# Second-phase products of a landmark-attention layer: three-part fp32r products against plain fp32 products on parts of the array

## The diff under test

The scores (SI), landmark scores (SIM) and aggregation (AT) are each computed as plain fp32 products, without high and low parts. A score product uses 64 of the 128 rows, two lie on the two halves and write to different PSUM banks; a landmark score product uses 32 rows and 64 output columns; an aggregation product uses all rows and 64 output columns, two lie side by side. The queries are copied once, half of them by ScalarE and half by VectorE, and so are the transposed probabilities. The low parts, their buffers and GpSimd's zeroing of M in each sequence go. The step tables of all engines are searched anew. Of the steps Q and TD the cut diff shows ScalarE's half; VectorE has the like for `g in range(2, 4)` and for `AT[:, 4:8]`.

```diff
                     elif kind == "SIM":
-                        for p in range(PAIRS):
-                            cols = slice((p % 2) * P, (p % 2) * P + P)
-                            mm = mm3(EB[p // 4][:, (p % 4) * P:(p % 4 + 1) * P], QLH[:, p // 2, cols], QLL[:, p // 2, cols],
-                                     KLH[:, p // 2, cols], KLL[:, p // 2, cols], True, True)
+                        for g in range(G):
+                            for i in range(4):
+                                r, at = slice(32 * i, 32 * i + 32), 64 * (i % 2)
+                                mm = nc.tensor.matmul(EB[i // 2][at:at + 64, g * LM:(g + 1) * LM], LMS[r, g, :],
+                                                      LMS[r, G + g, :], start=True, stop=True)
...
                     elif kind == "SI":
...
                         for g in range(G):
-                            q = (g, slice(s * P, (s + 1) * P))
-                            mm = mm3(SBANK[:, s * 1024 + g * 256:s * 1024 + (g + 1) * 256], QH[:, q[0], q[1]],
-                                     QL[:, q[0], q[1]], KLH[:, g, :], KLL[:, g, :], True, True)
+                            for q in range(2):
+                                r, at = slice(64 * q, 64 * q + 64), s * 1024 + (q * G + g) * P
+                                mm = nc.tensor.matmul(SBANK[:, at:at + P], Q[r, g, s * P:(s + 1) * P],
+                                                      KL[r, g, q * P:(q + 1) * P], start=True, stop=True)
...
                     elif kind == "AT":
...
                             for q in range(2):
                                 p = 2 * g + q
-                                mm = mm3(w[:, k * 256:(k + 1) * 256], MH[:, p, :], ML[:, p, :], ATH[:, p, :],
-                                         ATL[:, p, :], q == 0, q == 1)
+                                mm = nc.tensor.matmul(w[64 * q:64 * q + 64, k * 256:(k + 1) * 256], M[:, p, :],
+                                                      AT[:, q * G + g, :], start=True, stop=True)
...
                     elif kind == "Q":
-                        for k in range(2):
-                            g = 2 * half + k
-                            nc.scalar.activation(QH[:, g, :], SBANK[:, half * 512 + k * 256:half * 512 + (k + 1) * 256],
-                                                 ACT.Identity, bias=BIAS[:, g:g + 1]).then_inc(q_hi, 1)
+                        for g in range(2):
+                            ins = nc.scalar.activation(Q[:, g, :], SBANK[:, g * 256:(g + 1) * 256], ACT.Identity,
+                                                       bias=BIAS[:, g:g + 1])
+                        ins.then_inc(q_act, 1)
...
                     elif kind == "TD":
-                        nc.scalar.copy(ATH[:, 4 * half:4 * half + 4, s * P:(s + 1) * P],
-                                       w.rearrange("p (k m) -> p k m", k=4)).then_inc(c_hi, 1)
+                        nc.scalar.copy(AT[:, 0:4, s * P:(s + 1) * P], w.rearrange("p (k m) -> p k m", k=4)).then_inc(c_act, 1)
```

More of the change, by code:

```diff
@@ L70 @@
[L70 to L74, removed]
@@ L80 @@
-FF6.0 FF6.1 PJ7.0 PJ7.1 K0.0 K0.1 TU7.0 TU7.1 FF7.0 FF7.1 K0.2 K0.3
+V0.0 V0.1 LM V0.2 LMT V0.3 V0.4 SIM S0.0 S0.1 S0.2 V0.5 V0.6 S0.3 PINV0 V0.7 PINV1 ET0.0 S1.0 S1.1 ET0.1 PINV2 S1.2
+S1.3 ET0.2 AV0.0 AV0.1 ET0.3 PINV3 K1.0 K1.1 AV0.2 K1.2 K1.3 AV0.3 S2.0 ET1.0 S2.1 PINV4 ET1.1 S2.2 S2.3 PINV5 AV1.0
+ET1.2 AV1.1 ET1.3 PINV6 AV1.2 YT0 ET2.0 S3.0 ET2.1 AV1.3 S3.1 K2.0 K2.1 S3.2 K2.2 S3.3 K2.3 PINV7 ET2.2 S4.0 AV2.0
+AV2.1 ET2.3 PINV8 AV2.2 YT1 ET3.0 AV2.3 S4.1 S4.2 S4.3 ET3.1 PINV9 ET3.2 AV3.0 AV3.1 V1.0 V1.1 V1.2 V1.3 AV3.2 ET3.3
@@ new lines @@
+PINV10 S5.0 S5.1 YT2 V1.4 K3.0 V1.5 PINV11 ET4.0 AV3.3 V1.6 ET4.1 S5.2 PINV12 AV4.0 ET4.2 K3.1 K3.2 S5.3 K3.3 V1.7
+PINV13 ET4.3 AV4.1 AV4.2 YT3 PINV14 S6.0 S6.1 AV4.3 ET5.0 ET5.1 PINV15 S6.2 AV5.0 ET5.2 ET5.3 AV5.1 PINV16 YT4 S6.3
+AV5.2 AV5.3 PINV17 S7.0 ET6.0 S7.1 PINV18 S7.2 ET6.1 S7.3 PINV19 AV6.0 ET6.2 ET6.3 PINV20 AV6.1 AV6.2 YT5 Q0.0 AV6.3
+ET7.0 ET7.1 Q0.1 ET7.2 AV7.0 PINV21 SI0.0 AV7.1 ET7.3 PINV22 SI0.1 Q1.0 AV7.2 AV7.3 YT6 PINV23 Q1.1 TR0.0.0 PINV24
+YT7 TR0.0.1 TR0.1.0 TR0.1.1 MFIN SI1.0 AT0.0 AT0.1 SI1.1 PJ0.0 PJ0.1 Q2.0 TR1.0.0 TR1.0.1 Q2.1 TR1.1.0 TR1.1.1 TU0.0
@@ new lines @@
+TU0.1 SI2.0 AT1.0 AT1.1 FF0.0 SI2.1 FF0.1 PJ1.0 PJ1.1 Q3.0 Q3.1 TR2.0.0 TR2.0.1 TR2.1.0 TR2.1.1 TU1.0 SI3.0 TU1.1
+SI3.1 AT2.0 FF1.0 FF1.1 AT2.1 Q4.0 Q4.1 PJ2.0 PJ2.1 TR3.0.0 TR3.0.1 TR3.1.0 TR3.1.1 SI4.0 AT3.0 SI4.1 TU2.0 AT3.1
+TU2.1 FF2.0 FF2.1 PJ3.0 PJ3.1 Q5.0 Q5.1 TU3.0 TR4.0.0 SI5.0 TR4.0.1 TR4.1.0 TR4.1.1 TU3.1 FF3.0 AT4.0 AT4.1 SI5.1
+FF3.1 PJ4.0 PJ4.1 Q6.0 Q6.1 TR5.0.0 TR5.0.1 TR5.1.0 TR5.1.1 TU4.0 TU4.1 SI6.0 AT5.0 AT5.1 FF4.0 FF4.1 SI6.1 PJ5.0
+PJ5.1 TR6.0.0 TR6.0.1 Q7.0 Q7.1 TR6.1.0 TR6.1.1 TU5.0 TU5.1 SI7.0 AT6.0 AT6.1 FF5.0 SI7.1 FF5.1 PJ6.0 PJ6.1 TU6.0
@@ L81 @@
+TR7.0.0 TR7.0.1 TR7.1.0 TR7.1.1 TU6.1 FF6.0 AT7.0 AT7.1 FF6.1 PJ7.0 PJ7.1 K0.0 K0.1 TU7.0 TU7.1 FF7.0 FF7.1 K0.2 K0.3
 """)
 ACT_STEPS = steps("""
[L83 to L86, removed]
@@ L97 @@
-TD7.0.0 TD7.0.1 TD7.1.0 XN6.0 XN6.1 TD7.1.1 RO6.0 RO6.1 QZ6.0 ON5.0 QZ6.1 AD7.0 ON5.1 AD7.1 SC6.0 SC6.1 XT5 XT6
-XT7 ON6.0 XN7.0 K0.0 XN7.1 RO7.0 K0.1 ON6.1 RO7.1 QZ7.0 QZ7.1 SC7.0 SC7.1 K0.2 K0.3 ON7.0 ON7.1
+V0.0 XSB LM V0.1 V0.2 LMT V0.3 V0.4 SIM V0.5 KL V0.6 PINV0 EXP0.0 EXP0.1 V0.7 EXP0.2 EXP0.3 PINV1 ET0.0 ET0.1 ET0.2
+ET0.3 EXP1.0 K1.0 EXP1.1 K1.1 EXP1.2 EXP1.3 K1.2 K1.3 ET1.0 YC0 PINV4 ET1.1 PINV5 ET1.2 ET1.3 EXP2.0 EXP2.1 ET2.0
+EXP2.2 YC1 ET2.1 EXP2.3 K2.0 K2.1 K2.2 EXP3.0 K2.3 EXP3.1 ET2.2 ET2.3 EXP3.2 EXP3.3 ET3.0 PINV8 YC2 ET3.1 ET3.2 PINV9
@@ new lines @@
+EXP4.0 V1.0 V1.1 EXP4.1 V1.2 V1.3 ET3.3 V1.4 K3.0 EXP4.2 V1.5 ET4.0 YC3 V1.6 ET4.1 ET4.2 EXP4.3 K3.1 K3.2 K3.3 PINV12
+EXP5.0 V1.7 PINV13 ET4.3 EXP5.1 EXP5.2 EXP5.3 YC4 ET5.0 ET5.1 ET5.2 ET5.3 PINV16 YC5 EXP6.0 EXP6.1 PINV17 EXP6.2
+EXP6.3 ET6.0 ET6.1 ET6.2 EXP7.0 EXP7.1 ET6.3 PINV20 ET7.0 ET7.1 YC6 EXP7.2 EXP7.3 Q0.0 ET7.2 PINV21 ET7.3 EX0.0 EX0.1
+XT0 YC7 Q1.0 TD0.0.0 PINV24 MFIN TD0.1.0 AD0.0 AD0.1 EX1.0 EX1.1 XN0.0 TD1.0.0 XN0.1 RO0.0 Q2.0 RO0.1 TD1.1.0 QZ0.0
+QZ0.1 XT1 AD1.0 AD1.1 SC0.0 EX2.0 SC0.1 EX2.1 XN1.0 Q3.0 XN1.1 RO1.0 TD2.0.0 RO1.1 TD2.1.0 QZ1.0 ON0.0 QZ1.1 ON0.1
@@ new lines @@
+AD2.0 SC1.0 XT2 AD2.1 SC1.1 EX3.0 EX3.1 Q4.0 ON1.0 ON1.1 TD3.0.0 TD3.1.0 XN2.0 XN2.1 AD3.0 RO2.0 RO2.1 QZ2.0 AD3.1
+QZ2.1 SC2.0 EX4.0 SC2.1 EX4.1 XN3.0 XN3.1 RO3.0 Q5.0 QZ3.0 TD4.0.0 RO3.1 ON2.0 TD4.1.0 QZ3.1 ON2.1 AD4.0 AD4.1 SC3.0
+EX5.0 SC3.1 XT3 XT4 XT5 EX5.1 XN4.0 Q6.0 XN4.1 RO4.0 TD5.0.0 RO4.1 TD5.1.0 QZ4.0 QZ4.1 ON3.0 ON3.1 AD5.0 AD5.1 EX6.0
+SC4.0 SC4.1 EX6.1 TD6.0.0 XN5.0 XN5.1 Q7.0 RO5.0 RO5.1 TD6.1.0 QZ5.0 QZ5.1 ON4.0 AD6.0 AD6.1 ON4.1 SC5.0 EX7.0 SC5.1
+EX7.1 XT6 XT7 XN6.0 RO6.0 XN6.1 QZ6.0 ON5.0 TD7.0.0 RO6.1 TD7.1.0 ON5.1 QZ6.1 SC6.0 AD7.0 AD7.1 SC6.1 ON6.0 ON6.1
@@ L99 @@
+K0.0 XN7.0 XN7.1 K0.1 RO7.0 RO7.1 QZ7.0 QZ7.1 SC7.0 SC7.1 K0.2 K0.3 ON7.0 ON7.1
 """)
 DVE_STEPS = steps("""
[L101 to L104, removed]
@@ L115 @@
-YA6.0 YA6.1 TD7.0.0 TD7.0.1 AM6.0 AM6.1 TD7.1.0 TD7.1.1 ZS5.1 XT5 XT6 AD7.0 AD7.1 XT7 ZS6.0 YA7.0 YA7.1 ZS6.1
-AM7.0 K0.0 AM7.1 K0.1 ZS7.0 K0.2 ZS7.1 K0.3
+XSB V0.0 V0.1 V0.2 LMT V0.3 V0.4 SIM V0.5 M0.0 M0.1 M0.2 M0.3 MAX0 V0.6 V0.7 PINV1 ET0.0 ET0.1 M1.0 PINV2 M1.1 ET0.2
+M1.2 M1.3 MAX1 ET0.3 PINV3 K1.0 K1.1 K1.2 K1.3 ET1.0 YC0 M2.0 ET1.1 M2.1 M2.2 PINV5 M2.3 MAX2 ET1.2 ET1.3 YT0 ET2.0
+ET2.1 M3.0 K2.0 M3.1 YC1 M3.2 K2.1 M3.3 MAX3 PINV6 K2.2 K2.3 PINV7 ET2.2 ET2.3 YT1 M4.0 ET3.0 M4.1 M4.2 ET3.1 YC2
@@ new lines @@
+PINV9 ET3.2 M4.3 MAX4 V1.0 V1.1 V1.2 V1.3 ET3.3 M5.0 YT2 V1.4 PINV10 K3.0 V1.5 PINV11 YC3 ET4.0 V1.6 ET4.1 ET4.2 M5.1
+K3.1 M5.2 M5.3 K3.2 MAX5 K3.3 V1.7 PINV13 YT3 ET4.3 PINV14 M6.0 M6.1 YC4 ET5.0 ET5.1 PINV15 M6.2 ET5.2 ET5.3 M6.3
+MAX6 YC5 YT4 PINV17 M7.0 M7.1 PINV18 M7.2 ET6.0 ET6.1 PINV19 M7.3 MAX7 ET6.2 YT5 ET6.3 ET7.0 ET7.1 YC6 Q0.1 ET7.2
+PINV21 SH0.0 ET7.3 PINV22 SH0.1 SU0.0 SU0.1 PINV23 YT6 YC7 Q1.1 YT7 XT0 TD0.0.1 TD0.1.1 MFIN SH1.0 AD0.0 AD0.1 SH1.1
+SU1.0 YA0.0 YA0.1 SU1.1 AM0.0 TD1.0.1 AM0.1 Q2.1 TD1.1.1 XT1 SH2.0 AD1.0 AD1.1 SH2.1 SU2.0 ZS0.0 YA1.0 YA1.1 SU2.1
@@ new lines @@
+AM1.0 AM1.1 Q3.1 TD2.0.1 TD2.1.1 ZS0.1 SH3.0 SH3.1 AD2.0 AD2.1 XT2 SU3.0 ZS1.0 ZS1.1 SU3.1 Q4.1 YA2.0 YA2.1 TD3.0.1
+TD3.1.1 AM2.0 AM2.1 AD3.0 SH4.0 AD3.1 SH4.1 SU4.0 YA3.0 XT3 YA3.1 AM3.0 SU4.1 ZS2.0 Q5.1 AM3.1 ZS2.1 TD4.0.1 TD4.1.1
+SH5.0 AD4.0 AD4.1 SH5.1 SU5.0 YA4.0 ZS3.0 YA4.1 SU5.1 AM4.0 AM4.1 Q6.1 TD5.0.1 ZS3.1 TD5.1.1 SH6.0 AD5.0 AD5.1 SU6.0
+SH6.1 YA5.0 ZS4.0 YA5.1 SU6.1 AM5.0 AM5.1 TD6.0.1 Q7.1 TD6.1.1 ZS4.1 SH7.0 AD6.0 AD6.1 SH7.1 SU7.0 YA6.0 ZS5.0 YA6.1
+AM6.0 SU7.1 ZS5.1 AM6.1 TD7.0.1 TD7.1.1 XT4 XT5 AD7.0 AD7.1 XT6 ZS6.0 ZS6.1 YA7.0 YA7.1 XT7 K0.0 AM7.0 AM7.1 K0.1
@@ L117 @@
+ZS7.0 K0.2 ZS7.1 K0.3
 """)
 POOL_STEPS = steps("""
[L119 to L122, removed]
@@ L123 @@
-RE6.0 RE6.1 ZR6.0 YR7.0 YR7.1 ZR6.1 XT5 XT6 XT7 RE7.0 RE7.1 ZR7.0 ZR7.1
+NO0.0 NO0.1 XT0 BI0.0 BI0.1 NO1.0 YR0.0 YR0.1 NO1.1 BI1.0 BI1.1 RE0.0 RE0.1 NO2.0 YR1.0 YR1.1 NO2.1 ZR0.0 ZR0.1 BI2.0
```

(169 more changed lines are left out.)

37 lines of the change are left out of this document (2 added, 35 removed).

## The program it belongs to

```python
qkv = hidden_states @ Wqkv + bqkv
q, k, v = jnp.split(qkv, 3, axis=-1)              # then to heads; q is scaled
q_l = q.reshape(b, h, m, l, dh).mean(axis=3)      # landmarks: means of 32 tokens
k_l = k.reshape(b, h, m, l, dh).mean(axis=3)
attn1 = softmax(einsum('bhid,bhjd->bhij', q, k_l))     # scores, second phase (step SI)
attn2 = softmax(einsum('bhid,bhjd->bhij', q_l, k_l))   # landmark scores (step SIM)
attn3 = softmax(einsum('bhid,bhjd->bhij', q_l, k))     # first phase (step S)
attn2_inv = _moore_penrose_pinv(attn2, 6)              # steps PINV
out = attn1 @ (attn2_inv @ (attn3 @ v))                # outermost product: aggregation (step AT)
out = out.transpose(0, 2, 1, 3).reshape(b, n, d) @ Wout + bout
x = _layernorm(x + out)
x = _layernorm(x + int8_ffn(x, rhs))
```

## Baseline

| what | value |
|---|---|
| time, median of 3 runs | 3055.35 us (3053.57 to 3058.96) |
| profiled execution | 3051.62 us, span 3049.8 us |
| TensorE (PE) busy | 2888.1 us, 95% |
| VectorE (DVE) busy | 2224.5 us, 73% |
| ScalarE (ACT) busy | 1654.8 us, 54% |
| GpSimd (POOL) busy | 1179.1 us, 39% |
| 240 to 365 us, a second phase: PE / DVE / ACT / POOL busy of 125 us | 119.98 / 113.29 / 75.83 / 88.78 us |
| longest sum of TensorE waits for one releaser (FFN transpose for ScalarE) | 67.5 us |
| granted TensorE clock, mean | 0.981 |

### Its profile

How to read it: one execution, slowest core, us unless ns; L and a number is a source line. 1 busy time by engine, 2 the same in 40 slices (tenths; PEclk the granted TensorE clock), 3 DMA queues, 4 the chain that set the end, 5 groups by cost and what they waited for, 6 DMA issues and landing times.

```text
span 3049.8 us, 68652 instructions
## 1 busy us (share of the span) xinstructions
PE 2888.1 (95%) x25737; PEld 2571.9 (84%) x25808; DVE 2224.5 (73%) x4201; ACT 1654.8 (54%) x2957; POOL 1179.1 (39%) x1650
## 2 busy tenths in 40 slices
PE   6999989999899999999999999999999999899997
PEld 5898878988789888898878988899878988789985
DVE  6658966699556995568956798557985579755786
ACT  4545655456544664445655466544665456644565
POOL 5005840068300683006830178201781027800276
PEclk8999999999999999999999999999999999999998
DMA  5012210112101121011210112102221012200011
GB/s 191 2 37 66 80 57 2 57 55 75 53 2 64 56 73 47 2 64 60 70 47 2 64 63 70 44 2 67 67 66 40 29 50 67 85 10 29 29 53 46
DMA packets 84404, 155.74 MB, mean 51 GB/s; under 512 B 8256, under 2 KB 41024, under 8 KB 79680
## 3 DMA queue, kind: packets, MB, share of 16 engines
q1 hardware_dynamic: 81936, 150.76, 14.7%
q10 hardware_dynamic: 2096, 0.14, 0.0%
HBM read 112.33 MB, written 38.54 MB: 49 GB/s over the span
## 4 chain that ended last, share of the span: by engine, by line
issue 56%; POOL 23%; PE 18%; DVE 1%; ACT 1%; POOLq 1%; DMA 0%; ACTq 0%; DVEq 0%
POOL PR L491 4%; POOL ZB L499 4%; POOL XR L487 4%; POOL RSTD L467 3%; POOL ZB L500 3%; PE WORK L524 2%; PE WORK L525 2%; PE WORK L526 2%; PE SBANK L524 2%; PE SBANK L526 2%; PE SBANK L525 2%; PE EB L756 1%; POOL XL L457 1%; POOL NMR L468 1%; POOL RSTD L465 1%
## 5 line engine op out<-in xcount | busy, mean ns | idle before, releaser
L491 POOL TENSOR_TENSOR PR<-PR,SM 128x1024 f32<-128x1024 f32 x128 | 242.8, 1908 | 1546.4 <-DVE SM L1124 1546.4
L524 PE MATMUL WORK<-WSH,XH 128*128 128x256 f32 x1024 | 295.0, 288 | 3.5 <-issue 3.5
L524 PE MATMUL SBANK<-XH,WQH 128*128 128x256 f32 x1024 | 298.3, 291 | 0.0
L525 PE MATMUL WORK<-WSL,XH 128*128 128x256 f32 x1024 | 290.6, 284 | 0.0
L526 PE MATMUL WORK<-WSH,XL 128*128 128x256 f32 x1024 | 290.5, 284 | 0.0
L526 PE MATMUL SBANK<-XH,WQL 128*128 128x256 f32 x1024 | 289.3, 282 | 0.0
L525 PE MATMUL SBANK<-XL,WQH 128*128 128x256 f32 x1024 | 289.2, 282 | 0.0
L874 ACT CAST ETB<-WORK 128x512 fp32r<-128x512 f32 x256 | 147.7, 587 | 236.2 <-PE WORK L634 207.1
L994 DVE SCALAR_TENSOR_TENSOR KT<-WORK,BIAS,KT 64x512 fp32r<-64x512 f32 x256 | 192.0, 750 | 107.5 <-ACT KT L798 104.0
L798 ACT ACTIVATE KT<-WORK,BIAS 64x512 fp32r<-64x512 f32 x256 | 175.0, 683 | 175.9 <-PE WORK L526 172.5
L1083 DVE TENSOR_TENSOR ETB<-WORK,ETB 128x512 fp32r<-128x512 f32 x256 | 174.2, 688 | 124.0 <-ACT ETB L874 122.1
(11 more groups left out here) (178 smaller groups left out, 9049.1 us busy)
## 6 DMA issues: line engine op xcount, KB each, us to landing
XRAW<-in_turned_dram SPq DMA_DIRECT2D x64, 512.0 KB, 4.1
XR<-_attn_hidden_states_dram SPq DMA_DIRECT2D x128, 256.0 KB, 2.7
out_dram<-ZB SPq DMA_DIRECT2D x128, 256.0 KB, 2.1
WSH<-wo_split SPq DMA_DIRECT2D x8, 1024.0 KB, 4.9
WSL<-wo_split SPq DMA_DIRECT2D x8, 1024.0 KB, 8.2
WSH<-wv_split SPq DMA_DIRECT2D x7, 1024.0 KB, 4.9
WSL<-wv_split SPq DMA_DIRECT2D x7, 1024.0 KB, 6.9
QRHS<-q_kept SPq DMA_DIRECT2D x8, 512.0 KB, 5.1
```

Of the source, the lines that this page charges most:

```text
L491: nc.gpsimd.tensor_tensor(pr, pr, SM[:, s, :].rearrange("p (h a) -> p h a", a=1).to_broadcast([P, HEADS, LM]), ALU.mult).then_inc(b_norm, 1)
L524: nc.tensor.matmul(out_ap, lh, rh, start=start, stop=False)
L525: nc.tensor.matmul(out_ap, lh, rl, start=False, stop=False)
```

## On the chip

The kernel now needs 5.5% less time.

The changed kernel takes 2886.09 us, median of 4 runs (2884.37 to 2887.51), against 3054.46 us for the kernel before beside it (4 runs, 3053.27 to 3058.96). The ratio is 0.9446, 95% interval 0.943 to 0.9462: 168 us faster.

What follows compares the result with a forecast made beforehand. TensorE, busy for 95% of the span, was taken to set the time. Score and aggregation steps save 108 us, landmark scores some 10, nearer waits take 5 back: 113 us off 3055, so 2942 us, range 2895 to 3025.

Steps and rivals of the forecast that it cites:

- The main cause: Score and aggregation products: TensorE sets the time, its queue shortens as two plain fp32 products run at once; 108 us saved.
- The rival of the forecast: Score and aggregation steps: only opposite quarters overlap, each step takes 1.84 us plus 0.1, about 3173 us; slower: chance 0.16.
- The size of a step: Score and aggregation steps on TensorE: 0.92 us each plus perhaps 0.1 for changing over, for 1.44; 0.42 saved, times 256.
- The landmark scores: Landmark score products on TensorE: the change to them gives some 10 us.
- that takes waits off, not path: Copies of queries and probabilities: VectorE and ScalarE lose about half of them, which shortens waits only; no gain counted.
- nearer waits: TensorE's waits: its shorter queue brings other waits nearer, 5 us taken back from the gain.

## Review

### Why the prediction was wrong in size and right in kind

The forecast was 2942 us, 113 us faster, between 2895 and 3025; measured were 2886 us, 168 faster. TensorE's busy time was to fall by 118 us (108 for the scores and the aggregation, 10 for the landmark scores) and fell by 121; its idle time was to grow by 5 us and fell by 45. Nearly all of the miss is idle time.

**The main cause, forecast right.** The kernel is faster because TensorE is its longest queue and the scores and the aggregation now cost it less: a plain fp32 product alone costs 3.6 times as much per column as one of the three fp32r products (0.43 for 0.12 us at 256 columns), but it stands for three, and two of them run at once on two halves of the array. With both products of each pair put on the same half, a score step took 1.98 us for 1.09 and an aggregation step that stands alone 1.88 for 1.02, and the kernel 3100 us, which is 46 more than before. The rival of the forecast, that halves sharing rows or columns do not overlap, would have made the kernel slower than before in this way (it said 3173), and it fell.

**The size of a step, forecast right.** 0.92 us and 0.1 for changing over, 1.02 in all, was the estimate. Measured were 1.09 us for a score step (0.9 and 0.2), 0.94 for an aggregation step beside another and 1.02 for one alone, for 1.44 before. 256 steps give 106 us, against 108. Luck had a part in it: the forecast took the price of plain fp32 from the durations of single instructions (273 beside 294 ns), which are not what a product costs. By the starts one alone costs 0.22 us for 128 columns and 0.43 for 256, which came out near its 0.23 and 0.46.

**The landmark scores, mis-sized.** The forecast put "some 10 us" without a working; changed alone on the old kernel they gave 30 us. TensorE's wait for the high and low parts (1.24 us a sequence) comes to 10 us by itself, though half of it moved to the next step when they were changed alone. The 24 products of 128 columns ran 0.11 us apart, almost as dear as products of 256: 2.73 us a sequence, for 0.62 now, which is 17 us. Some 10 more came with TensorE's clock, which in the profile before fell to the lower of its two levels for 6.8 to 10.2 us in three of the eight first phases, at this wait, and with the landmark scores changed did not.

**The step that failed: "that takes waits off, not path".** The forecast gave the lighter VectorE and ScalarE nothing and took 5 us back for nearer waits; and it had no term at all for the new step tables. TensorE was idle for 162 of 3050 us before and for 117 of 2884 after; some 10 of the 45 us between them are the wait of the landmark scores. That idle time was there to be won or to grow, and the forecast left it nearly as it was. With the new products, the old tables and copies of queries and probabilities as heavy as before the kernel took 2978.5 us, 77 us less than before, with the feed-forward transposes waiting 103 us for ScalarE instead of 67.5. The single copies took that to 2934.4 us, the new tables to 2886.1. So of the 168 us about 77 came with the products by themselves (30 of them the landmark scores), 44 with the halved copies, 48 with the tables. In another order of the parts the shares are others: at heavy copies the tables are worth 14 us, and under the new tables the halved copies are worth 79. The copies made heavy again were doubled ones, side by side on the two engines, where the kernel before had a low part made behind the high part; so the split is approximate. Tables and copies need one another: the new tables start a duo's first aggregation product 0.5 us behind the last copy that it reads (median), the old ones 1.95 us, and a second copy takes 0.6 to 0.7 us. So close an order pays only when the copies are few.

**A sum that came out near for another reason.** With the old tables the kernel took 2934.4 us, close to the forecast's 2942. But 2942 was put together from too little for the landmark scores (10 for 30), and from the scores and the aggregation arriving in full (108), where 120 less 30, some 90 us, arrived, the gain of the halved copies among them; that difference supposes that the parts add up.

What stays open is which places in the new tables matter: they were swapped as a whole. The time of the two phases shows only that it is the second phase's (181.1 to 175.2 us a sequence), not the first's (180.5 to 180.1).

### What to carry to other kernels

When a change shortens the bottleneck engine's work and that of the engines that feed it, price both: part of the first is given back in waits if the feeders keep their load, and a fixed order of steps that fits the old lengths leaves part of the gain lying. Before pricing a re-ordering at nothing, add up the bottleneck's waits in the stage of the change, since that is what an order can win. For products with few rows or few output columns, plain fp32 on two halves of the array can beat three fp32r products on the whole of it, as long as neighbours in the queue lie on different halves.
